# Attention values and row sums of two head groups computed together, into two PSUM banks

## The edit

The four groups of a sample are attended in two pairs, in the 15 turns that also project. The first pair stands behind the tenth head's scores, the second behind the first four value projections, where the fourth group stood. In a pair the value products of both groups come first, one into bank `PV` and one into bank `E`, and then the row sums of both. The row sums of the odd groups read a second buffer of pair sums, which lies in `pg32`. VectorE's order changes with it: the first group is normalised later, the third behind the second half of the queries' low parts, and the first two maxima stand between the third and the fourth group. In GpSimd's order, the low parts of the first two groups' output come two heads later.

```diff
--- before.py
+++ after.py
@@ -138,6 +138,7 @@
         rstd = sb("rstd", [P, KC])
 
         o32 = a32
+        pair_sums = [pts[:, :, :], pg32[:, :, :]]
         x1T = xs[:, :, :].rearrange("p a (k t) -> p a k t", k=KN)
         aT = cs[:, :, :].rearrange("p a (k t) -> p a k t", k=KN)
         xk = xs[:, :, :].rearrange("p a (k n) -> p a k n", k=KC)
@@ -412,10 +413,10 @@
 
                         after(pool, exp_done, cb, k + 1)
                         if k % 4 == 0:
-                            after(pool, PV_full, cb, k // 4)
-                        pool.tensor_tensor(pts[:, k % 4, :], pt[:, k % 8, 0:C], pt[:, k % 8, C:2 * C],
+                            after(pool, PV_full, cb, max(k // 4 - 1, 0))
+                        pool.tensor_tensor(pair_sums[(k // 4) % 2][:, k % 4, :], pt[:, k % 8, 0:C], pt[:, k % 8, C:2 * C],
                                            ALU.add).then_inc(pts_done[0], 1)
-                        if k == 11:
+                        if k == 13:
                             out_low(0)
                     if nb is None:
                         out_low(0)
@@ -712,7 +713,7 @@
                     dve.tensor_tensor(dst, bank_[:, :].rearrange("p (a t) -> p a t", a=2), hi.bitcast(F32),
                                       ALU.subtract).then_inc(done[0], 1)
 
-                AB = [PV] if nb is not None else [PV, EB]
+                AB = [PV, EB]
 
                 def attended(g):
 
@@ -723,8 +724,7 @@
                             after(dve, aL_done, nb, 2)
                         after(dve, oL_done, cb, 0)
                     after(dve, PV_full, cb, g + 1)
-                    if len(AB) > 1:
-                        after(dve, o32_done, cb, g)
+                    after(dve, o32_done, cb, g)
                     src = AB[g % len(AB)]
                     dve.reciprocal(rec[:, :], src[:, C:2 * C]).then_inc(rec_done[0], 1)
                     after(dve, rec_done, cb, g + 1)
@@ -804,7 +804,7 @@
                     sum_x1()
                 if projects:
                     k_low(0)
-                if attends:
+                if attends and not projects:
                     attended(0)
                 if projects and attends:
                     sum_x1()
@@ -815,20 +815,25 @@
                     x1T_low(1)
                 if projects and not attends:
                     k_low(1)
+                if attends and projects:
+                    attended(0)
+                if projects:
+                    q_low(0)
                 if attends:
                     attended(1)
-                if projects:
-                    q_low(0)
                 if pb is not None:
                     stats(pb)
+                if projects:
+                    q_low(1)
                 if attends:
                     attended(2)
-                if projects:
-                    q_low(1)
+                if projects and attends:
+                    maximum(0)
+                    maximum(1)
                 if attends:
                     attended(3)
                 if projects:
-                    for n in range(10):
+                    for n in range(2 if attends else 0, 10):
                         maximum(n)
                 if attends:
                     final(0)
@@ -1014,8 +1019,7 @@
 
 
                 TB = ST if nb is not None else ST + DB
-                AB = [PV] if nb is not None else [PV, EB]
-                ATTEND_AT = [5, 9, 13] if nb is not None else [7, 11, 15]
+                AB = [PV, EB]
 
                 def scores_t(k):
 
@@ -1035,9 +1039,6 @@
                     last.then_inc(ST_full[0], 1)
 
                 def attend(g):
-
-                    if cb is None:
-                        return
                     if g == 0:
                         after(pe, V_done, cb, 2)
 
@@ -1046,27 +1047,36 @@
                             after(pe, m32_done, nb, 2)
                     after(pe, exp_done, cb, 4 * g + 4)
 
-                    if g >= len(AB):
-                        after(pe, o32_done, cb, g - len(AB) + 1)
+                    if g >= 2:
+                        after(pe, o32_done, cb, g - 1)
+                    elif g == 1 and nb is not None:
+                        after(pe, AL_done, nb, 1)
                     elif g == 1:
                         after(pe, out_done, cb, 0)
-                    dst = AB[g % len(AB)]
                     for s in range(2):
                         for j in range(4):
                             h = 4 * g + j
-                            pe.matmul(dst[DH * j:DH * j + DH, 0:C], vt[:, s, DH * h:DH * h + DH],
+                            pe.matmul(AB[g % 2][DH * j:DH * j + DH, 0:C], vt[:, s, DH * h:DH * h + DH],
                                       pt[:, (g % 2) * 4 + j, s * C:(s + 1) * C], start=(s == 0), stop=(s == 1))
+
+                def row_sums(g):
                     if nb is None:
                         for s in range(2):
                             for j in range(4):
-                                last = pe.matmul(dst[DH * j:DH * j + DH, C:2 * C], ones[:, :],
+                                last = pe.matmul(AB[g % 2][DH * j:DH * j + DH, C:2 * C], ones[:, :],
                                                  pt[:, (g % 2) * 4 + j, s * C:(s + 1) * C], start=(s == 0), stop=(s == 1))
                     else:
                         after(pe, pts_done, cb, 4 * g + 4)
                         for j in range(4):
-                            last = pe.matmul(dst[DH * j:DH * j + DH, C:2 * C], ones[:, :], pts[:, j, :],
-                                             start=True, stop=True)
+                            last = pe.matmul(AB[g % 2][DH * j:DH * j + DH, C:2 * C], ones[:, :],
+                                             pair_sums[g % 2][:, j, :], start=True, stop=True)
                     last.then_inc(PV_full[0], 1)
+
+                def attend_pair(i):
+                    for g in (2 * i, 2 * i + 1):
+                        attend(g)
+                    for g in (2 * i, 2 * i + 1):
+                        row_sums(g)
 
                 def v_matmuls(lo, hi):
 
@@ -1086,7 +1096,7 @@
                                 pe.wait_ge(w_low[0], CUT_LOW[3])
 
                             if nb is not None and i == 0:
-                                after(pe, AL_done, nb, 1)
+                                after(pe, o32_done, cb, G)
                             elif nb is not None:
                                 after(pe, out_done, cb, 1)
                         if w % 6 == 0:
@@ -1100,8 +1110,11 @@
                 for k in range(H):
                     scores_t(k)
 
-                    if attends and k in ATTEND_AT:
-                        attend(ATTEND_AT.index(k))
+                    if attends and projects and k == 9:
+                        attend_pair(0)
+                    if attends and not projects and k in (7, 11, 15):
+                        attend((k - 7) // 4)
+                        row_sums((k - 7) // 4)
                     if projects and attends:
 
                         if k == 1:
@@ -1137,7 +1150,7 @@
                         pe.wait_ge(w_low[0], CUT_LOW[2])
                     v_matmuls(0, 4 if attends else 24)
                 if attends and projects:
-                    attend(G - 1)
+                    attend_pair(1)
 
 
                 V_AT = {0: (4, 6), 1: (6, 10), 2: (10, 13), 3: (13, 17), 4: (17, 19), 5: (19, 21), 6: (21, 24)}
@@ -1165,6 +1178,7 @@
                     o_matmuls(18, 24)
                 if not projects:
                     attend(G - 1)
+                    row_sums(G - 1)
 
                     for half in range(2):
                         for i in range(KC):
```

More of the change, by code:

```diff
@@ L817, in turn @@
                     k_low(1)
+                if attends and projects:
+                    attended(0)
+                if projects:
+                    q_low(0)
                 if attends:
                     attended(1)
-                if projects:
-                    q_low(0)
                 if pb is not None:
                     stats(pb)
-                if attends:
-                    attended(2)
                 if projects:
@@ L828, in turn @@
                 if attends:
+                    attended(2)
+                if projects and attends:
+                    maximum(0)
+                    maximum(1)
+                if attends:
                     attended(3)
                 if projects:
-                    for n in range(10):
+                    for n in range(2 if attends else 0, 10):
                         maximum(n)
```

## What the kernel has to compute

```python
# x, ctx: (16, 256, 512); first layer, then:
a = layer_norm(ctx, ln_gamma, ln_beta)
Q = (x1 @ Wq.T).reshape(B, 256, 16, 32).transpose(0, 2, 1, 3)
K = (a @ Wk.T).reshape(B, 256, 16, 32).transpose(0, 2, 1, 3)
V = (a @ Wv.T).reshape(B, 256, 16, 32).transpose(0, 2, 1, 3)
scores = jnp.einsum('bhtd,bhsd->bhts', Q, K) * 32 ** -0.5
attn = jax.nn.softmax(jnp.where(mask, scores, -jnp.inf), axis=-1)
out = jnp.einsum('bhts,bhsd->bhtd', attn, V)
out = out.transpose(0, 2, 1, 3).reshape(B, 256, 512) @ Wo.T
return x1 + jnp.tanh(gate) * out
```

## Where the time went without the edit

| | |
|---|---|
| median of 3 timed runs | 779.75 us (777.76 to 781.2) |
| profiled execution, span from first to last instruction | 776.4 us |
| mean granted TensorE clock | 0.985 |
| TensorE matmul busy | 751.3 us (97%), 5970 instructions |
| VectorE busy | 587.2 us (76%) |
| ScalarE busy | 517.6 us (67%) |
| GpSimd busy | 366.0 us (47%) |
| chain that ended last, TensorE's share | 93% |

### Profiler output for the unedited kernel

How to read it: one execution, slowest core, us unless ns; L and a number is a source line. 1 busy time by engine, 2 the same in 40 slices (tenths; PEclk the granted TensorE clock), 3 DMA queues, 4 the chain that set the end, 5 groups by cost and what they waited for, 6 DMA issues and landing times.

```text
span 776.4 us, 17717 instructions
## 1 busy us (share of the span) xinstructions
PE 751.3 (97%) x5970; PEld 641.2 (83%) x5970; DVE 587.2 (76%) x1011; ACT 517.6 (67%) x870; POOL 366.0 (47%) x366
## 2 busy tenths in 40 slices
PE   3899999999999999999999999999999999999997
PEld 3788898888888888888888889888888988888874
DVE  7567787877879687777968788786887878778675
ACT  4594857668586766867667585776758577685831
POOL 6636445444545454455454445544544455445401
PEclk9789999999999999999999999999999999999999
DMA  7350422324131342513224152322414133240320
GB/s 251 96 123 30 120 58 83 74 69 122 56 95 42 90 101 65 126 56 87 50 75 116 56 128 63 82 55 69 122 56 113 56 91 69 69 122 30 73 67 28
DMA packets 33285, 64.68 MB, mean 83 GB/s; under 512 B 7009, under 2 KB 8689, under 8 KB 31217
## 3 DMA queue, kind: packets, MB, share of 16 engines
q1 hardware_dynamic: 33264, 64.41, 30.5%
HBM read 21.90 MB, written 8.40 MB: 39 GB/s over the span
## 4 chain that ended last, share of the span: by engine, by line
PE 93%; DVE 3%; DMA 1%; issue 1%; ACT 1%; POOL 1%; SPq 1%; POOLq 0%; ACTq 0%; DVEq 0%
PE C L878 24%; PE D L878 23%; PE E L878 11%; PE ST L1033 8%; PE PV L1057 7%; PE ST L998 5%; PE D L998 3%; PE PV L1067 3%; PE PV L931 2%; PE D L887 2%; PE C L956 2%; PE PV L1012 1%; DVE mx L773 1%; DMA xin<-x 1%; DMA qst<-qst 0%
## 5 line engine op out<-in xcount | busy, mean ns | idle before, releaser
L416 POOL TENSOR_TENSOR pts<-pt 128x256 f32<-128x256 f32 x240 | 174.9, 742 | 217.0 <-ACT pt L513 142.8
L513 ACT ACTIVATE pt<-ST 128x512 f32<-128x512 f32 x248 | 138.9, 587 | 105.8 <-PE ST L1033 105.8
L729 DVE RECIPROCAL rec<-PV 128x256 f32<-128x256 f32 x62 | 109.0, 1758 | 25.8 <-PE PV L1067 22.2
L773 DVE TENSOR_REDUCE mx<-ST 128x2 f32<-128x512 f32 x160 | 106.7, 683 | 12.6 <-PE ST L998 10.7
L878 PE MATMUL C<-wv,cs 128*128 128x512 f32 x384 | 109.2, 395 | 0.0
L878 PE MATMUL D<-cs,wk 128*128 128x256 f32 x768 | 102.6, 283 | 0.0
L878 PE MATMUL D<-xs,wq 128*128 128x256 f32 x768 | 100.8, 281 | 0.0
L878 PE MATMUL E<-wo,os_ 128*128 128x512 f32 x360 | 99.7, 399 | 0.2 <-DVE res L793 0.2
L878 PEld LDWEIGHTS D<-cs,wk 128*128 128x128 f32 x768 | 96.6, 191 | 0.3
L1033 PE MATMUL ST<-qst,kst 99*128 99x256 f32 x496 | 96.5, 292 | 0.0
L878 PEld LDWEIGHTS D<-xs,wq 128*128 128x128 f32 x768 | 95.0, 188 | 0.0
(11 more groups left out here) (119 smaller groups left out, 1187.0 us busy)
## 6 DMA issues: line engine op xcount, KB each, us to landing
cin<-ctx SPq DMA_DIRECT2D x16, 512.0 KB, 3.5
xin<-x SPq DMA_DIRECT2D x16, 512.0 KB, 4.4
kst<-ks SPq DMA_DIRECT2D x128, 64.0 KB
kst<-kst SPq DMA_DIRECT2D x32, 256.0 KB
qst<-gp SPq DMA_DIRECT2D x128, 64.0 KB
qst<-qst SPq DMA_DIRECT2D x32, 256.0 KB
out<-res SPq DMA_DIRECT2D x15, 512.0 KB, 3.0
pt<-wkT SPq DMA_DIRECT2D x1, 1024.0 KB, 7.3
```

The source lines that it names most:

```text
L416: pool.tensor_tensor(pts[:, k % 4, :], pt[:, k % 8, 0:C], pt[:, k % 8, C:2 * C], ALU.add).then_inc(pts_done[0], 1)
L513: act.activation(pt[:, k % 8, :], TB[k % len(TB)][:, :], ACT.Exp, scale=SCALE).then_inc(exp_done[0], 1)
L729: dve.reciprocal(rec[:, :], src[:, C:2 * C]).then_inc(rec_done[0], 1)
L773: dve.tensor_reduce(mx[:, :, n], SB[n][:, :].rearrange("p (a s) -> p a s", a=2), AX.X, ALU.max).then_inc(max_done[0], 1)
```

## Forecast, written ahead of the run

TensorE, busy for 97% of the span, was taken to bound the kernel. Waits of 2.6 us less 0.7 saved made 1.9 a sample, 28 us over 15 samples, some absorbed: 805 us predicted, range 784 to 818.

## On the chip

New time over old: 1.0556, so slower.

The changed kernel takes 821.5 us (820.42 to 825.38), the kernel before 780.2 us in the same runs: a ratio of 1.0556, with a 95% interval of 1.0523 to 1.0589. It is slower by 41 us; 805 was forecast, with a range up to 818.

A forecast was written before the change was run, and what follows sets the result against it.

The forecast's parts named there:

- the sum: Per sample on TensorE: 2.6 us lost to waits less 0.7 saved, 1.9 us, over 15 samples 28 us.
- The wait for the third maximum: VectorE normalises third and fourth groups behind the second pair; maximum comes after 7.6 us, TensorE wants it after 6.6: 0.9 us.
- three new waits: TensorE waits at the ninth exponential's reused buffer, the third maximum and the seventh scores: together 2.6 us a sample.
- The saving: On TensorE, each of two visits saved gives 0.33 us, so 0.7 us a sample.
- three such losses of 0.11: In a TensorE visit, 0.11 us lost at the switch from values to row sums, as much on entering and leaving.
- the forecast chain: ScalarE, ninth to thirteenth exponential, nearly full with copies: 7.6 us with the release, against TensorE's 6.4.
- the late release of the ninth exponential's buffer: The first pair's row sums release it late: 1.2 us of waiting, 0.2 more for the next scores.
- The early scores: With the first visit gone, TensorE's seventh scores overtake their exponential by 0.3 us.
- discount: Of the 28 us lost over 15 samples, some was expected to be absorbed.
- The strongest other side: ScalarE's copies and the maxima have slack, waits vanish, 0.7 us times 15 gives 769 us; faster had chance 0.11.

## Afterwards

### Why the kernel got slower, and why the prediction fell short

**Main cause.** The change made TensorE wait for ScalarE and VectorE, about 3.6 us a sample, and saved it 0.65. Before, TensorE had gone to each group's products and row sums at a place of its own (a visit), spread between the scores, and that had given those engines time; with the visits drawn together in pairs TensorE came to the scores too early, and the exponentials and maxima that free their banks came too late. Four changes of order, with all the work of the change kept, brought 821.5 us down to 772.2, below the kernel before (778.0 in the same runs, ratio 0.9914, 0.9888 to 0.994). They put the row sums of a pair's first group directly behind its values (TensorE), the copy of the first layer's output behind two exponentials and two later exponentials ahead of copies of queries (ScalarE), and the second group's normalisation ahead of the queries' low part (VectorE). So the pairs as such cost TensorE nothing; the waits are the loss.

**What failed in the sum.** The wait for the third maximum was put at 0.9 us and took 1.37; the restarts behind the waits, 0.4 us a sample, were put at nothing; and 3 us were taken off as absorbed, where a turn absorbed nothing.

**What bounds the kernel, and the direction: right.** The prediction said that TensorE has no gap before, and that three new waits outweigh the saving. All three came, and no other of that size.

**The saving: right in size.** It put 0.7 us a sample on two visits saved. Measured, a turn grew by 2.92 us while its waits with restarts come to 3.57, which leaves 0.65. The rows of the third visit in the kernel before show where a visit pays:

```profile
361.90 0.40 PE L1033 MATMUL ST<-qst,kst 99*128 99x256 f32 x2
362.23 1.07 PE L1057 MATMUL PV<-pt,vt 128*32 128x256 f32 x16
363.12 0.61 PE L1067 MATMUL PV<-pts,ones 128*32 128x256 f32 x8
363.67 0.51 PE L1033 MATMUL ST<-qst,kst 99*128 99x256 f32 x2
364.01 1.57 PE L878 MATMUL D<-xs,wq 128*128 128x256 f32 x12
```

From start to start the way from the scores into the visit takes 0.33 us and the first scores behind it 0.34, where 0.24 is usual, and its row sums take 0.55, where those of a pair's first group, with another group's behind them, take 0.43. That is 0.09, 0.10 and 0.12. The prediction also counted three such losses of 0.11, but put one between the values and the row sums of a group; in the 772.2 us kernel row sums directly behind the values take 0.43, so nothing is lost there. The Trainium skill, page "TensorEngine Tiling (Array Packing)", section "Key Properties", says that changing the tiling mode drains TensorE; the trace agrees in what entering and leaving a visit costs, 0.31 us together.

**The third maximum: mis-sized, 0.9 us forecast, 1.37 measured, 1.47 with the restart.** (By the prediction's own terms, 7.6 less 6.6, it was 1.0.) The prediction took VectorE as free when the third group's row sums are released. It wasn't: the change put the second group behind the queries' low part, where VectorE first idled 2.88 us, and the small operations of the statistics then ran beside GpSimd's and took 2.8 us (382.59 to 385.42) where they took 0.8 before, single ones 0.66 to 1.12 us in place of 0.15 to 0.17. The reciprocal began at 385.94, the release came at about 385.5. With the second group moved ahead of that low part, the kernel took 814.5 us; a turn came down by 0.50 us, and by distances of starts 0.89 of the 1.37 was left, which shows this share. The slow operations end with GpSimd's: the one of 1.12 us ended at 383.71, and GpSimd's subtraction, begun at 382.40 with 1.29 us, at 383.69. The Trainium skill, page "SBUF — State Buffer", section "Who interferes with whom", says that the port pair which VectorE and GpSimd share is an exclusive lock, and that a VectorE instruction with two inputs in SBUF contends with a GpSimd instruction that reads SBUF; the trace agrees in this pair of instructions. The runs moved the statistics and didn't take GpSimd's work away, so the share of the lock itself is only read from the trace.

**ScalarE: the forecast chain right, a second one left out.** The prediction gave the late release of the ninth exponential's buffer 1.4 us through a chain full of copies. Measured were 0.44 at the eleventh scores, 0.92 at the fifteenth and 0.03 at the sixteenth, with 0.2 for restarts. From the start of the pair's first row sums (372.24) to the end of the thirteenth exponential (379.84) it took 7.60 us, as the prediction had it. But with three copies moved into ScalarE's idle time ahead of the ninth exponential the kernel stayed at 821.7 us. What the prediction missed is a second chain that ends within 0.1 us of the first: ScalarE's high part of the queries also waits for TensorE's second query tile (it began 0.35 us behind the start of the scores that follow the tile, and still 0.27 with those copies away), and two copies stood between it and the thirteenth exponential. With two exponentials moved ahead of those copies, on top of the 814.5 us kernel, 799.2 us were left, 1.14 us less a turn, and the wait at the fifteenth scores was gone; that order shortens both chains. In the kernel before, the third group's visit stood between the fourteenth and fifteenth scores and hid this.

**The early scores: 0.3 us forecast, 0.41 measured, 0.51 with the restart.** Close, and small.

**Restarts and discount: left out and wrong.** Scores behind a wait took 0.34 us to the next start instead of 0.24; four such restarts of 0.1 us a sample stood nowhere in the sum. And the prediction took 3 us off its 28 as absorbed. In a turn nothing was: TensorE has no slack, so its waits added up. The sum of 1.9 us a sample should have been 2.9, or 44 us over 15 samples, where the spans of the profiled executions differ by 42 and the medians by 41.

**The strongest other side: well named.** The prediction gave 769 us if the waits vanished. They don't by themselves; with the four changes of order they nearly do, at 772.2 us.

### What to carry to other kernels

When work of the bounding engine is merged, ask what it hid where it stood: look up which results of other engines the next instruction needs, and follow each chain back to what it really waits for, which may be the bounding engine itself. On an engine without gaps, add the waits up, each with its restart, and take nothing off for absorption. Before a merge is given up for its waits, move the other engines' instructions so that whatever frees a bank or a buffer comes first; but moving one wait away can uncover the next: with two maxima moved ahead of the fourth group's normalisation the wait for the third maximum went, two others came, and the kernel still took 818.75 us.

### What the runs showed of the hardware

- A pair of scores behind a wait takes 0.10 us longer to the next start (0.34 in place of 0.24 us).
- VectorE's operations on 128x2 elements, 0.15 to 0.17 us before, took up to 1.19 us beside GpSimd's additions and subtractions. The mean of the first went from 162 to 1001 ns.
- The values and row sums of two groups in alternation, in the 772.2 us kernel, into `PV` and `E`, took 2.73 us a pair (351.71 to 354.44), as long as both values first and both row sums behind in the changed kernel (383.04 to 385.77): the order inside a visit costs nothing, and releases the first group 0.87 us earlier.
